# A conv block with its first convolution split by row parity, its second reading x1 directly, its statistics summed over DRAM, and its fp32 tiles issued by row tile

## The chip, the cores and the metric

One core of one Trainium2 chip. The metric is the device time of the whole program in microseconds (us). Engine names are those of the profile: PE (TensorE matmul), PEld (its weight loads), DVE (VectorE), ACT (ScalarE), POOL (GpSimd), SP (SyncE, which here only issues DMAs).

## The reference, cut to what matters

The input x is (8, 32, 128, 128) fp32: eight images of 32 channels.

```
q1, s1 = quantize(gn(x))            # GroupNorm over 16 groups; one absmax for the whole tensor
q2, s2 = quantize(weight)           # 32x32x3x3, integer values in [-127, 127]
x1 = x + conv3x3(q1, q2) * (s1*s2/127**2) + bias
h  = lrelu(instnorm(disco(gn(x1), weight1)))
x2 = x1 + lrelu(instnorm(disco(h, weight2)))
```

`disco` is a 3x3 convolution whose kernel is `einsum('oik,khw->oihw', w, PSI)`; PSI is zero in the corners, so five taps are left. Both GroupNorms and both InstanceNorms need sums over a whole image before the next convolution of that image may use them. The two disco convolutions run in fp32, the quantized one in fp16.

## The kernel before, in words

**Layout.** An image lies on 128 partitions: 32 channels times 4 bands of 32 rows. PSUM is used as one tensor `ring` of 8 banks: banks 0 to 3 take the first half (g = 0) of a convolution's output, banks 4 to 7 the second half. A half is 16 products per tap: PE is addressed as 4 by 4 tiles of 32x32, tile (r, c) taking band r of the input and writing chunk c (8 rows, of which half a chunk of 512 columns at a time) into bank r. `half` (L963 to L986) loops over taps, then over c, then over r:

```
for c in range(QUADS):
    for r in range(QUADS):
```

So a half of the first convolution (v = 0, nine taps, fp16) is 144 matmuls. A half of the second (v = 1) or third (v = 2) is 80; each of these is two matmul records and two weight loads in the trace, since the operands are fp32.

**Order of the work.** `ORDER` (L48 to L51) interleaves the three convolutions of different images on PE: (0, t+2), (1, t+1), (2, t) for t = 0 to 5, with three convolutions ahead of that and three behind. I call one turn of t an iteration. Each engine has its own list written out by hand, in program order, with semaphore waits between them; no engine passes over a waiting instruction.

**What each engine does for one image.** POOL scales and rounds x to int16 (`to_low`, L628), converts to fp16 (`to_q`, L635), adds the bias to the second copy of x (`add_bias`, L643), computes scale and shift of each norm (`normalise`, L572 to L577) and adds the result to x1 (`output`, L648). DVE adds the first convolution into x1 (`x1_add`, L817), takes the statistics (`x1_stats` L824, `conv_stats` L832), aggregates and spreads them (L724 and L838, L726 and L840), and aggregates the gathered moments (L734). ACT writes the normalised x1 into the padded tile `apad` (`make_a`, L451), copies PSUM out (`take`, L440 for the second convolution, L442 for the third), and applies norm and leaky ReLU (`make_h` L460, `norm_out` L468). PE also sums statistics across partitions: a small 128x128 matmul (`gather`, L917) placed inside the halves by `GATHERS`.

**Around a half.** `half` waits with `wait_pairs(v0, b0, g, 2)` until the four banks it overwrites have been read. The banks are read in pairs: statistics by DVE, then the copy by ACT.

**DMA.** SP issues all of them in one order (L300 to L390): loads of x in a first layout (`xa`) and again in a second (`xb`, L345), row halos inside SBUF (`band_halo` L317 and L318, `a_edges` L336 to L339), and stores (`store`, L358). `load_xb(0)` waits for POOL's rounding, since the copy overwrites the first x. At the end the order is store(B-3), h_edges(B-2), h_edges(B-1), store(B-2), store(B-1).

Of the kernel before, what the change touches and what calls it, by code (L numbers as in the profile page):

```python
# [27 lines left out]
TAPS9 = [(dy, dx) for dy in (0, -1, 1) for dx in (-1, 0, 1)]  # L28
# [17 lines left out]


# [6 lines left out]
GATHERS = {(0, 1, 1): [(5, "x1", 0)], (1, 0, 1): [(3, "x1", 1)], (0, 2, 1): [(5, "c1", 0)]}  # L54
for _t in range(B - 2):
    GATHERS[2, _t, 0] = [(3, "x1", _t + 2)]
    GATHERS[2, _t, 1] = [(3, "c1", _t + 1)]
for _t in range(B - 3):
    GATHERS[0, _t + 3, 1] = [(5, "c2", _t)]
GATHERS[1, B - 1, 1] = [(3, "c2", B - 3)]  # L60
GATHERS[2, B - 2, 0] = [(5, "c1", B - 1)]
GATHERS[2, B - 1, 1] = [(3, "c2", B - 2)]
GATHER_SET = {(s, n): 1 - g for (_, _, g), of in GATHERS.items() for _, s, n in of}
GATHER_SET["c2", B - 1] = 0
GATHER_COL = {"x": 0, "x1": 0, "c1": 64, "c2": 128}
X_GATHER_BANK = BANKS - 1
# [38 lines left out]
def conv_block_kernel(nc, xa_d, xb_d, w0_d, bias_d, w12_d, const_d, out_d):  # L105
    psi = disco_psi()
    with ExitStack() as ctx:
# [7 lines left out]

        xs = sb("xs", [P, 7 * COLS], F32)
        apad = [sb(f"apad{p}", [P, QUADS, CHUNK + 2, PITCH], F32) for p in range(2)]
        hpad = [sb(f"hpad{p}", [P, BAND + 2, PITCH], F32) for p in range(2)]
        qpad = sb("qpad", [P, BAND + 2, PITCH], F16)
        low = sb("low", [P, COLS], I16)  # L120
        w0t = sb("w0t", [P, 9, C], F16)
        w12t = sb("w12t", [P, 2, 5, C], F32)
        const = sb("const", [P, 2 * P + 3 * (GN_MEMBERS + IN_MEMBERS)], F32)
        single = sb("single", [P, 10], F32)
# [13 lines left out]
        spread = {s: sb(f"spread_{s}", [P, members[s], 3], F32) for s in STAGES}  # L138
        moments = {s: sb(f"moments_{s}", [P, 2], F32) for s in STAGES[1:]}
# [28 lines left out]
        w0 = staged(9 * C)  # L168
        w0_s = staged(9 * C)
        w_prod = staged(PRODUCTS * 2 * C)[0:C].rearrange("p (n v o) -> p n v o", n=PRODUCTS, v=2)  # L170

# [3 lines left out]

        def x_again(b):
            return slot(b - 6) if b >= 6 else slot(b)

        def x1_of(b):
            return slot(b - 6) if b >= 6 else slot(b)  # L180

        def c2_of(t):
            return slot(2) if t == B - 1 else slot(6)

        q_one = flat(apad[1]).bitcast(F16)[:, 0:(BAND + 2) * PITCH].rearrange("p (r c) -> p r c", c=PITCH)

        def low_of(b):
            return flat(hpad[b]).bitcast(I16)[:, 0:COLS] if b < 2 else low[:]
# [9 lines left out]
        def gather_bank(s, n):  # L198
            return QUADS * GATHER_SET[s, n]
# [7 lines left out]
        x_in_again = {b: sem(f"x_in_again{b}") for b in (6, 7)}  # L207
# [21 lines left out]
        a_border = sem("a_border")  # L229
        h_border = sem("h_border")  # L230
        stat_bn = {s: sem(f"stat_bn_{s}") for s in STAGES}
        stat_step = {s: sem(f"stat_step_{s}") for s in STAGES}
        spread_ready = {s: sem(f"spread_ready_{s}") for s in STAGES}
        spread_sums = sem("spread_sums")
        gathered = {s: sem(f"gathered_{s}") for s in STAGES}
        moments_ready = {s: sem(f"moments_ready_{s}") for s in STAGES}
        pool_step = {s: sem(f"pool_step_{s}") for s in STAGES}
        norm_ready = {s: sem(f"norm_ready_{s}") for s in STAGES}
        low_act = sem("low_act")
# [4 lines left out]
        a_halo = [sem(f"a_halo{p}") for p in range(2)]  # L244
        h_halo = [sem(f"h_halo{p}") for p in range(2)]
        biased_act = sem("biased_act")
        biased_pool = sem("biased_pool")
        a_ready = sem("a_ready")
# [4 lines left out]
        out_norm = sem("out_norm")  # L253
        out_pool = sem("out_pool")
        out_dve = sem("out_dve")
        stored_of = [sem(f"stored{t}") for t in range(3)]
        stored = sem("stored")

        def bands(tile):
# [40 lines left out]
        def _(sp):  # L300
# [69 lines left out]
            for t in range(B - 2):  # L370
# [5 lines left out]
                if t >= 1:  # L376
                    store(t - 1)
# [680 lines left out]
```

## Time and profile before

| | |
|---|---|
| median of 2 runs | 411.85 us (411.39 to 412.32) |
| the profiled execution, its own time | 409.37 us |
| its span, first to last instruction | 407.6 us |
| PE busy | 249.6 us (61%), 7528 matmuls |
| PEld busy | 148.9 us (37%) |
| DVE busy | 250.6 us (61%) |
| ACT busy | 218.3 us (54%) |
| POOL busy | 216.0 us (53%) |
| DMA | 61.39 MB, 17651 packets, 151 GB/s over the span |
| mean granted clock of TensorE | 0.911 |

How to read it. A busy share is an average over stages with different limits, so the time is read by stage. Matmuls are pipelined: one record spans the latency of its matmul, and many overlap. In a row, `x16` is the count, "[1.56 <-issue]" is the idle time ahead of it and what ended it; "issue" is time in which the engine waited for nothing that the profile shows. PEclk is the granted clock as a share of the full 2.4 GHz; it has two levels, 1.00 and 0.50.

### The profile page before, as it was taken

Reading aid. Unit: us, or ns where it says so; the run is one execution under the profiler, and the core shown is the slowest. Engines: PE = TensorE matmul, PEld = TensorE weight load, DVE = VectorE, ACT = ScalarE, POOL = GpSimd, SP = SyncE. Lnnn points to the kernel's source line nnn. Section 1 sums busy time; section 2 is a strip of 40 time slices with the busy share of each in tenths; the row PEclk is TensorE's granted clock in tenths of the full one; section 3 lists DMA queues with packets and bytes.
Section 4 is the critical chain, followed back from the end, with each engine's and each line's share of the span. In section 5 each row is a group of like instructions: output and inputs, shape, how many; then the busy total and the mean of one; then the engine's idle time right before and its main releaser. Section 6 shows DMA issues by size and latency. Waiting matters only on the chain.

```text
span 407.6 us, 16194 instructions
## 1 busy us (share of the span) xinstructions
PE 249.6 (61%) x7528; PEld 148.9 (37%) x7528; DVE 250.6 (61%) x379; ACT 218.3 (54%) x185; POOL 216.0 (53%) x238
## 2 busy tenths in 40 slices
PE   0000100434478798789659956997896999627910
PEld 0000100423344464456327543554554654303500
DVE  1839899445975674776636563749748755504374
ACT  1089993204034734863853584359468558806364
POOL 0299866092394451994848396469844640630000
PEclk9999999958869699999969996999999999958975
DMA  8999500046061260262892268233622222040027
GB/s 267 391 428 417 215 1 0 0 158 269 3 220 44 51 222 5 53 236 107 281 282 114 85 234 266 108 139 93 254 113 55 109 90 68 27 191 11 5 103 309
DMA packets 17651, 61.39 MB, mean 151 GB/s; under 512 B 3376, under 2 KB 12944, under 8 KB 13456
## 3 DMA queue, kind: packets, MB, share of 16 engines
q1 hardware_dynamic: 17584, 60.36, 40.7%
q8 instruction: 59, 0.97, 1.0%
q14 instruction: 8, 0.07, 0.0%
HBM read 38.34 MB, written 16.78 MB: 135 GB/s over the span
## 4 chain that ended last, share of the span: by engine, by line
PE 43%; DVE 17%; issue 11%; POOL 10%; ACT 9%; DMA 7%; SPq 1%; DVEq 0%; POOLq 0%; ACTq 0%
PE ring L979 41%; DVE amax L759 7%; DMA xs<-xb_dram 4%; ACT xs L442 3%; DVE bn_c L832 3%; DMA hpad<-w_dram 2%; POOL xs L648 2%; DVE xs L847 2%; PE ring L917 2%; POOL apad L597 2%; ACT hpad L460 2%; DVE xs L817 1%; DVE bn_c L739 1%; DVE bn_x L824 1%; ACT apad L451 1%
## 5 line engine op out<-in xcount | busy, mean ns | idle before, releaser
L832 DVE BATCH_NORM_STATS2 bn_c<-ring 128x6 f32<-128x512 f32 x128 | 79.6, 685 | 60.4 <-PE ring L979 60.4
L979 PE MATMUL ring<-hpad,w12t 32*32 32x512 f32 x2560 | 97.8, 609 | 15.1 <-DMA hpad<-hpad 11.5
L979 PE MATMUL ring<-apad,w12t 32*32 32x512 f32 x2560 | 96.8, 635 | 9.0 <-issue 4.7
L979 PEld LDWEIGHTS ring<-apad,w12t 32*32 32x32 f32 x2560 | 53.4, 106 | 46.4 <-issue 30.7
L979 PEld LDWEIGHTS ring<-hpad,w12t 32*32 32x32 f32 x2560 | 48.6, 103 | 45.4 <-issue 28.8
L979 PE MATMUL ring<-qpad,w0t 32*32 32x512 f16 x2016 | 43.1, 429 | 35.6 <-issue 15.4
L440 ACT COPY hpad<-ring 128x1024 f32<-128x1024 f32 x32 | 32.2, 1014 | 53.3 <-DVE bn_c L832 53.3
L648 POOL TENSOR_TENSOR xs<-xs 128x1024 f32<-128x1024 f32 x24 | 56.3, 2368 | 2.7 <-ACT xs L468 2.7
L442 ACT COPY xs<-ring 128x1024 f32<-128x1024 f32 x32 | 31.9, 1007 | 37.3 <-DVE bn_c L832 37.3
L817 DVE SCALAR_TENSOR_TENSOR xs<-ring,single,xs 128x1024 f32<-128x1024 f32 x32 | 39.7, 1279 | 18.6 <-PE ring L979 13.5
L451 ACT ACTIVATE apad<-xs,params 128x1536 f32<-128x1536 f32 (+1 forms) x24 | 36.6, 1534 | 17.1 <-POOL params L577 17.1
L572 POOL TENSOR_SCALAR var_eps<-moments_c 128x1 f32<-128x1 f32 x16 | 3.0, 190 | 79.6 <-DVE moments_c L734 79.3
L979 PEld LDWEIGHTS ring<-qpad,w0t 32*32 32x32 f16 x2016 | 27.4, 90 | 48.0 <-issue 20.4
L460 ACT ACTIVATE hpad<-hpad,params 128x1536 f32<-128x1536 f32 (+1 forms) x24 | 35.0, 1526 | 18.0 <-POOL params L577 18.0
L468 ACT ACTIVATE xs<-xs,params 128x1024 f32<-128x1024 f32 x32 | 37.1, 1230 | 9.9 <-POOL params L577 9.7
L824 DVE BATCH_NORM_STATS2 bn_x<-xs 128x6 f32<-128x512 f32 x64 | 39.8, 678 | 0.0
L643 POOL TENSOR_SCALAR xs<-xs,single 128x2048 f32<-128x2048 f32 x14 | 27.6, 1983 | 11.0 <-DMA xs<-xb_dram 11.0
L759 DVE TENSOR_REDUCE amax<-apad 128x1 f32<-128x4096 f32 (+1 forms) x7 | 26.3, 3788 | 6.9 <-POOL apad L597 6.9
L628 POOL TENSOR_SCALAR low<-xs,q_scale,q_shift 128x1024 int16<-128x1024 f32 x24 | 28.4, 1199 | 0.0
L635 POOL TENSOR_SCALAR qpad<-low 128x1024 f16<-128x1024 int16 x24 | 24.5, 1050 | 4.3 <-PE ring L979 4.3
L401 ACT ACTIVATE qpad<-xs 128x4096 f16<-128x4096 f32 x4 | 14.4, 3610 | 17.7 <-DMA xs<-xa_dram 17.7
L572 POOL TENSOR_SCALAR var_eps<-moments_x 128x1 f32<-128x1 f32 x8 | 1.5, 191 | 41.8 <-DVE moments_x L734 41.7
(87 smaller groups left out, 230.1 us busy)
## 6 DMA issues: line engine op xcount, KB each, us to landing
xs<-xa_dram SPq DMA_DIRECT2D x9, 2048.0 KB, 10.4
xs<-xb_dram SPq DMA_DIRECT2D x8, 2048.0 KB, 9.1
out_dram<-xs SPq DMA_DIRECT2D x14, 1024.0 KB, 4.1
apad<-apad SPq DMA_DIRECT2D x16, 192.0 KB, 2.8
hpad<-xa_dram SPq DMA_DIRECT2D x1, 2048.0 KB, 9.0
out_dram<-xs SPq DMA_DIRECT2D x4, 512.0 KB, 2.9
apad<-apad SPq DMA_DIRECT2D x16, 48.0 KB, 3.1
hpad<-hpad SPq DMA_DIRECT2D x16, 48.0 KB, 7.3
```

Source lines behind the costliest of these rows:

```text
L440: nc.scalar.copy(to, got.rearrange("p b (y c) -> p b y c", c=IMG)).then_inc(taken[1], 1)
L442: nc.scalar.copy(halves(c2_of(t), g, pair), got).then_inc(taken[2], 1)
L451: nc.scalar.activation(chunks(apad[b % 2])[:, :, ROW_SETS[n], :], rows4(x1_of(b))[:, :, ROW_SETS[n], :], ACT.Identity, bias=param(shift["x ...
L460: nc.scalar.activation(rows, rows, ACT.Prelu, bias=param(shift["c1"], t), scale=param(scale["c1"], t), alpha=SLOPE).then_inc(h_ready, 1)
L468: nc.scalar.activation(y, y, ACT.Prelu, bias=param(shift["c2"], t), scale=param(scale["c2"], t), alpha=SLOPE).then_inc(out_norm, 1)
L628: nc.gpsimd.tensor_scalar(piece(low_of(b), n), piece(source, n), q_scale[:, b:b + 1], q_shift[:, b:b + 1], ALU.mult, ALU.add).then_inc(low ...
L648: nc.gpsimd.tensor_tensor(x, x, piece(c2_of(t), n), ALU.add).then_inc(out_pool, 1)
L759: nc.vector.tensor_reduce(amax[:, n:n + 1], gn_tile(b)[:, c0:c1], AX.X, ALU.max, apply_absolute_value=True).then_inc(max_done, 1)
L817: nc.vector.scalar_tensor_tensor(x, pair_of(g, pair), dequant[:], x, ALU.mult, ALU.add).then_inc(taken[0], 1)
L824: ins = nc.vector.bn_stats(bn["x1"][:, QUADS * g + r, :], x1_of(b)[:, at:at + HCOLS])
L832: ins = nc.vector.bn_stats(bn[f"c{v}"][:, QUADS * g + k, :], ring[:, QUADS * g + k, :])
L979: ins = nc.tensor.matmul(ring[C * c:C * (c + 1), QUADS * g + r, :].rearrange("p (y x) -> p y x", x=IMG), w, window(v, b, r, c, g, dy, dx), ...
```

## The change

Seven things change together.

1. **First convolution by row parity.** x is laid out with (half image, row parity, channel) on the partitions. A tile is 64x32 (both parities of one half image as input), and there are 2 by 4 of them. Twelve packed taps replace nine: 96 matmuls a half instead of 144. `quantised` works a half in two parts p (output parity), each with its own bank pair, its own wait and its own semaphore increment; the halos are needed only for a part's last three taps.
2. **x1 as input of the second convolution.** x1 lives in one of five padded tiles (`live` and parts of `xs`). The scale of its GroupNorm goes into the weights (`scale_taps`, POOL) and the mean into the border (`frame`, DVE). `make_a` and `apad` are gone. A constant per channel that is left in the output is taken off by the InstanceNorm behind it.
3. **Bias on ACT** (`add_bias`), four pieces an image, instead of POOL.
4. **Sums over DRAM.** Except for three of the 24 (`BY_PE`), a statistic is written to DRAM and read back spread over the partitions, both by SP, and SP waits for the write before it issues the read.
5. **Bank pairs.** `bank_of` puts row tiles r and r+2 side by side; DVE and ACT read pairs (n, n+2).
6. **Order.** SP's, ACT's and DVE's lists are re-arranged; `load_xb(0)` and `(1)` now wait only for the maxima of the first GroupNorm; from image 5 on a load waits for the store of image b - 5; `h_edges(B-2)` stands ahead of `store(B-3)`. Loads and stores go in quarters, to and from padded rows.
7. **Tile order.** In `half`, r is the outer loop and c the inner.

The diff, cut to its core:

```diff
-GATHERS = {(0, 1, 1): [(5, "x1", 0)], (1, 0, 1): [(3, "x1", 1)], (0, 2, 1): [(5, "c1", 0)]}
...
+GATHERS = {(0, 1, 0): (6, "x1", 0), (2, B - 2, 0): (4, "c1", B - 1)}
+BY_PE = {("x1", 0), ("c1", B - 1), ("c2", B - 1)}
...
             def load_xb(b):
                 if b == 0:
+                    sp.wait_ge(max_done, 6)
+                elif b == 1:
+                    sp.wait_ge(max_done, 7)
+                elif b == 2:
                     sp.wait_ge(low_act, 2)
-                sp.wait_ge(low_pool, low_pool_count(b, 4) if b else 2)
-                sp.dma_start(x1_of(b), xb_d[b, :, :]).then_inc(xb_in[b], 16)
+                    sp.wait_ge(low_pool, low_pool_count(1, 4))
+                elif b < LIVE:
+                    sp.wait_ge(q_pool, 4 * (b - 2))
+                if b >= LIVE:
+                    sp.wait_ge(stored_of[b - LIVE], 16 * QUADS)
+                for n in BIAS_ORDER:
+                    sp.dma_start(inner(x1_of(b))[:, n], grid(xb_d[b, :, n * PIECE:(n + 1) * PIECE])
+                                 ).then_inc(xb_in[b], 16)
+
+            def write_share(s, b):
+                sp.wait_ge(stat_step[s], b + 1)
...
+                sp.dma_start(to, own_stat[s][:, 1:3]).then_inc(written[s], 16)
+
+            def read_share(s, b):
+                sp.wait_ge(written[s], 16 * shares(s, b))
+                if s == "x1":
+                    of = stat_d[s].rearrange("k f q e -> k (f q) e")
+                    for f in range(2):
+                        sp.dma_start(share[s][f:P:2, :, 1:3], of.unsqueeze(0).to_broadcast(
+                            [QUADS, C // 2, GN_MEMBERS, 2])).then_inc(shared[s], 16)
+                else:
+                    sp.dma_start(share[s][:, :, 1:3], stat_d[s].unsqueeze(0).to_broadcast(
+                        [QUADS, C, IN_MEMBERS, 2])).then_inc(shared[s], 16)
...
             for t in range(B - 2):
                 if t + 3 < B:
                     load_xb(t + 3)
...
                 h_edges(t)
+                if t >= 1:
+                    write_share("c2", t - 1)
+                    read_share("c2", t - 1)
+                x1_edges(t + 2)
                 if t + 3 < B:
                     q_edges(t + 3)
                 if t >= 1:
-                    store(t - 1)
...
+                    store(t - 1, 0)
+                write_share("x1", t + 2)
+                if t >= 1:
+                    store(t - 1, 1)
+                read_share("x1", t + 2)
+                write_share("c1", t + 1)
+                read_share("c1", t + 1)
+                if t >= 1:
+                    store(t - 1, 2)
+                    store(t - 1, 3)
+            write_share("c2", B - 3)
+            read_share("c2", B - 3)
             h_edges(B - 2)
+            for n in range(QUADS):
+                store(B - 3, n)
             h_edges(B - 1)
...
@@ ACT, one iteration
                 for n in range(3):
                     make_h(t, n)
+                take(1, t + 1, 0, 0)
+                take(1, t + 1, 0, 1)
                 if t >= 1:
                     for n in range(QUADS):
                         norm_out(t - 1, n)
-                for g in range(2):
-                    take(1, t + 1, g, 0)
-                    take(1, t + 1, g, 1)
+                take(1, t + 1, 1, 0)
+                take(1, t + 1, 1, 1)
+                if t + 3 < B:
+                    add_bias(t + 3)
                 take(2, t, 0, 0)
-                make_a(t + 2, 0)
                 take(2, t, 0, 1)
-                make_a(t + 2, 1)
@@ DVE, one iteration
                 x1_add(b, 0)
-                x1_stats(b, 0, 0)
+                x1_add(b, 1)
+                x1_stats(b, 0)
+                if t == 0:
+                    group_moments("c1", 0)
+                conv_stats(1, t + 1, 0)
                 if t >= 1:
                     group_moments("c2", t - 1)
...
+                x1_stats(b, 1)
+                own_of("x1", b)
                 conv_stats(1, t + 1, 1)
                 group_moments("x1", b)
+                frame(b)
                 conv_stats(2, t, 0)
                 group_moments("c1", t + 1)
@@ PE
+            def quantised(b, g):
+                for p in range(2):
+                    wait_set(0, b, g, p + 1)
...
+                    for near in (True, False):
...
+                        for dx in (0, -1, 1):
+                            tap = (3 * p + 1 + dx) * 2 + (0 if near else 1)
+                            for c in range(QUADS):
+                                m = 1 + 4 * QUADS * g + 4 * c + (0 if near else 2 * p - 1)
+                                for i in range(2):
+                                    q = slice(2 * C * i, 2 * C * (i + 1))
+                                    ins = nc.tensor.matmul(ring[C * c:C * (c + 1), bank_of(g, 2 * i + p), :]...
+                    ins.then_inc(conv_done[0], 1)
...
-                    for c in range(QUADS):
-                        for r in range(QUADS):
+                    for r in range(QUADS):
+                        for c in range(QUADS):
                             q = slice(C * r, C * (r + 1))
-                            w = w0t[q, k, :] if v == 0 else w12t[q, v - 1, k, :]
+                            w = w1s[b % 2][q, k, :] if v == 1 else w12t[q, 1, k, :]
```

## Rows read from the trace of the kernel before

**Rows 1.** Busy time by stage; columns as the first row names them, x is a count.

```profile
core 0: us, PE busy (x) PEld busy (x) DVE busy (x) ACT busy (x) POOL busy (x), PEclk, DMA share, GB/s
0.00:164.50 164.50, 67.64 (x1909) 43.06 (x1914) 106.78 (x146) 75.47 (x62) 87.07 (x116) 0.91 0.45 168
164.50:337.30 172.80, 145.10 (x4672) 86.91 (x4656) 112.18 (x185) 105.35 (x91) 115.59 (x107) 0.96 0.45 155
337.30:407.60 70.30, 36.83 (x968) 18.88 (x968) 31.61 (x48) 37.52 (x34) 13.30 (x16) 0.80 0.26 99
...
164.50:196.70 32.20, 28.41 (x957) 17.03 (x952) 23.17 (x37) 21.14 (x19) 25.05 (x24) 1.00 0.41 148
196.70:235.70 39.00, 30.12 (x956) 18.51 (x945) 21.98 (x38) 21.10 (x19) 25.07 (x24) 0.91 0.54 180
```

**Rows 2.** The chain of waits around 164 us: start us, us, what.

```profile
164.58 1.31 DVE bn_c L832 x2
...
169.44 1.36 PE ring L979 x80
```

**Rows 3.** Who waited for whom on PE: engine, line, releaser: us, times, longest.

```profile
PE ring L979 <- issue: 21.4, 12, 5.0
```

**Rows 4.** PE's timeline (start us, us, what); the last two by a shorter and longer cut.

```profile
128.81 2.41 PE L979 MATMUL ring<-qpad,w0t 32*32 32x512 f16 x143
...
369.69 5.54 PE L979 MATMUL ring<-hpad,w12t 32*32 32x512 f32 x160 [0.40 <-DVE moments_c L734]
...
290.03 0.72 PE L979 MATMUL ring<-apad,w12t 32*32 32x512 f32 x16 [1.56 <-issue]
...
290.03 1.15 PE L979 MATMUL ring<-apad,w12t 32*32 32x512 f32 x32 [1.56 <-issue]
```

**Rows 5.** Duration of all records of a line: ns min/median/max.

```profile
L979 PEld LDWEIGHTS ring<-hpad,w12t x2560: 101/104/172, 149.8 to 387.4; 32*32 32x32 f32 x197
L979 PE MATMUL ring<-hpad,w12t x2560: 584/590/1058, 149.8 to 387.8; 32*32 32x512 f32 x197
```

**Rows 6.** Groups by line on DVE, ACT and POOL: count, busy us, mean ns.

```profile
L832 DVE BATCH_NORM_STATS2 bn_c<-ring 128x6 f32<-128x512 f32 x128 | 79.6, 685 | 60.4 <-PE ring L979 60.4
L817 DVE SCALAR_TENSOR_TENSOR xs<-ring,single,xs 128x1024 f32<-128x1024 f32 x32 | 39.7, 1279 | 18.6 <-PE ring L979 13.5 <-ACT xs L478 5.0
...
L468 ACT ACTIVATE xs<-xs,params 128x1024 f32<-128x1024 f32 x32 | 37.1, 1230 | 9.9 <-POOL params L577 9.7
L451 ACT ACTIVATE apad<-xs,params 128x1536 f32<-128x1536 f32 x16 | 26.7, 1677 | 0.0
L478 ACT ACTIVATE xs<-xs,single 128x1024 f32<-128x1024 f32 x4 | 4.3, 1136 | 16.0 <-DMA xs<-xb_dram 16.0
...
L648 POOL TENSOR_TENSOR xs<-xs 128x1024 f32<-128x1024 f32 x24 | 56.3, 2368 | 2.7 <-ACT xs L468 2.7
L643 POOL TENSOR_SCALAR xs<-xs,single 128x2048 f32<-128x2048 f32 x14 | 27.6, 1983 | 11.0 <-DMA xs<-xb_dram 11.0
```

**Rows 7.** The chain of waits in the first stage.

```profile
86.19 8.22 DMA xs<-xb_dram
...
116.41 8.53 DMA xs<-xb_dram
125.04 3.93 POOL xs L643 x2
```

**Rows 8.** Timeline of the last stage, SP's stores and halos and PE behind them.

```profile
355.36 4.93 SPq L358 DMA_DIRECT2D out_dram<-xs  x2
...
364.68 4.07 PE L979 MATMUL ring<-hpad,w12t 32*32 32x512 f32 x64 [11.46 <-DMA hpad<-hpad]
```

**Rows 9.** DMA issues: engine, count, KB each, us from issue to landing.

```profile
xs<-xb_dram SPq DMA_DIRECT2D x8, 2048.0 KB, 9.1
...
hpad<-hpad SPq DMA_DIRECT2D x16, 48.0 KB, 7.3
...
single<-bias_dram SPq DMA_DIRECT2D x1, 0.5 KB, 2.1
```

More of the change, by code:

```diff
@@ L44 @@
 GN_ORDER = [0, 1, 2, 3, 4, 5, 6, 7]
+LIVE = 5
+TAPS_0 = 12
 ORDER = [(0, 0), (0, 1), (1, 0)]
@@ L295, in low_pool_count, with shares @@
             return 2 + 4 * (b - 1) + n
+        def shares(s, n):
+            return sum((s, m) not in BY_PE for m in range(n + 1))
         block = ctx.enter_context(nc.Block())
@@ L517, in _ @@
             take(1, z, 1, 1)
+            take(2, t, 0, 0)
             for n in range(3):
                 make_h(z, n)
-            for g in range(2):
-                take(2, t, g, 0)
-                take(2, t, g, 1)
+            take(2, t, 0, 1)
+            for n in range(2):
+                take(2, t, 1, n)
             take(2, z, 0, 0)
@@ new lines, in frame @@
+            def frame(b):
+                tile, mean = x1_of(b), moments["x1"][:, 0:1]
+                dve.wait_ge(moments_ready["x1"], b + 1)
+                if b == 0:
+                    dve.wait_ge(zeros_set, 1)
+                sides = tile[:, :, 1:1 + CHUNK, 0:PITCH:PITCH - 1]
+                nc.vector.tensor_scalar(sides, zeros[:, 0:QUADS * CHUNK * 2].rearrange(
+                    "p (r y s) -> p r y s", r=QUADS, s=2), mean, None, ALU.add)
+                nc.vector.tensor_scalar(tile[0:C, 0, 0, 1:1 + IMG], zeros[0:C], mean[0:C], None, ALU.add)
+                nc.vector.tensor_scalar(tile[P - C:P, QUADS - 1, CHUNK + 1, 1:1 + IMG], zeros[P - C:P], mean[P - C:P],
+                                        None, ALU.add).then_inc(frame_ready, 1)
@@ L914, in _, with gather @@
         def _(pe):
-            def gather(s, n, bank):
-                pe.wait_ge(spread_ready[s], n + 1)
-                nc.tensor.matmul(gather_out(s, bank), gather_w[s], spread[s][:].rearrange("p j e -> p (j e)"),
+            def gather(s, b):
+                pe.wait_ge(spread_ready[s], b + 1 - shares(s, b))
+                nc.tensor.matmul(gather_out(s, gather_bank(s)), gather_w[s], spread[s][:].rearrange("p j e -> p (j e)"),
                                  start=True, stop=True).then_inc(gathered[s], 1)
@@ L1054 @@
     out = nc.dram_tensor("out_dram", (B, P, COLS), F32, kind="ExternalOutput").ap()
-    conv_block_kernel(nc, *ins, out)
+    stat = {"x1": nc.dram_tensor("stat_x1", (C // 2, 2, QUADS, 2), F32, kind="Internal").ap()}
+    for s in ("c1", "c2"):
+        stat[s] = nc.dram_tensor(f"stat_{s}", (C, QUADS, 2), F32, kind="Internal").ap()
+    conv_block_kernel(nc, *ins, out, stat)
     r = run_bass_kernel_spmd(nc, [arrays], core_ids=[0])
```

523 lines of the change are left out of this document (262 added, 261 removed).

## The prediction

> **What bounds the kernel now.** I read the busy time by stage first [rows 1]. Cut at the ends of the third convolution, the span has three stages: 164.5 us up to the end of convolution 2 of image 0, 172.8 us for five iterations (34.6 each), and 70.3 us for the last three convolutions and the final output. In the middle stage PE is busy for 145.1 of 172.8 us. It is the engine with the least slack, but at 84% not the whole story. An undisturbed iteration takes 32.2 us, a disturbed one 39.0, at a mean clock of 0.91; of the five, two are of the second kind.
>
> An undisturbed iteration on PE is four fp32 halves of about 5.5 us, two fp16 halves of about 2.4 us [rows 4], and 32.2 - 22.2 - 4.8 = 5.2 us of waits and gathers. One wait comes back each time [rows 2]: convolution 2 ends, DVE's statistics start at 164.58, ACT copies two bank pairs, and only at 169.44 does the second half of convolution 0 start. The first half is worth 2.4 of these 4.9 us, so PE loses about 2.5. The disturbances are "issue" [rows 3]: 21.4 us in 12 waits, the longest 5.0, in which PE waited for nothing shown; the low clock follows them.
>
> In the first stage the path runs over the second copy of x: it lands 8.22 and 8.53 us after the chain turns to it, and POOL's bias comes behind that for 3.93 [rows 7]. In the last stage, PE waits 11.46 us for a halo, which SP could not issue because it stood behind two stores until 360.3 [rows 8].
>
> **The tile order of the fp32 halves.** I cost it at zero, and this needs an argument, since it is the part with the largest possible price. Sixteen first passes of a tap start and end within 0.72 us [rows 4]; one record lasts about 0.59 [rows 5], so all sixteen start within some 0.13 us, the fifth (same row tile as the first, another column tile) among them. In the long run, a half's 80 tiles take 5.54 us, that is 69 ns a tile. Both passes of the sixteen are over after 1.15 us [rows 4]; less the 0.13 of staggered starts, a tile lives 1.02 us. 1.02 over 0.069 gives 15 tiles in flight. So the rate is set by how many tiles are under way, not by which neighbours they are. Both orders come back to the same place after 16 tiles, so the sum is unchanged. What can appear is queueing of the loads at one row tile. The bounds: nothing, or one load of 104 ns exposed per tile [rows 5], 2560 tiles times (104 - 69) = 90 us, and with both loads exposed 2560 times (208 - 69) = 356 us. I take nothing, as the sixteen starts in 0.13 us are 8 ns apart and the two loads of each are in there too: loads clearly do not queue at their recorded length.
>
> The Trainium skill, TensorE: Matmul & The Clock Gate, section "The mechanism", says that a weight load overlaps matmuls in flight only when its row group differs. In the new order three of four loads follow a matmul of their own row group, so by that rule the change would be a large loss (the second rival). The trace speaks against its strict form: the fifth tile starts while the first of its row runs.
>
> **The other parts, by stage.** I lay out one iteration from the end of convolution 2 (time 0) with durations of this trace.
>
> *PE.* Convolution 0 goes from 144 to 96 matmuls a half, but on 8 places instead of 16, so each place does 12 instead of 9. If its time goes by instructions: 96 times 2.41/144 = 1.6 us. If by matmuls per place: at most 12 times 2.41/9 = 3.2. A 64x32 tile is nowhere in the trace. I take 2.6, nearer the second, since with half the places the places rather than the instructions should be full. Its two parts wait separately, with copies finished at about 2.4 and 3.7 us, so the second half runs on almost at once: +0.4 for both halves and -2.5. Of the other 2.7 us of waits I give 1.5 to the three gathers that go (an estimate). PE then needs 32.2 + 0.4 - 2.5 - 1.5 = 28.6 us, 28 with the rest of its waits shorter.
>
> *DVE.* It is busy 22 to 23 us an iteration now [rows 1]: 24 statistics of 0.655 (1.31 for two, [rows 2]) and four additions of 1.28. The additions become 8 of 512 columns (between 640, half of 1279, and 685, a statistic of that size [rows 6]; I take 0.66: +0.2), `frame` adds three small ones (0.7, estimated), the spreading goes: 23 to 24. *ACT.* loses `make_a` (1.25 + 2 times 1.68 = 4.6) and gains the bias (4 times 1.14 = 4.6): unchanged at 21. *POOL* loses the bias (2 times 1.98) [rows 6]. None of these exceeds PE.
>
> *Sums over DRAM.* This is what takes PE's place. The shortest landing is 2.1 us (0.5 KB), a 48 KB halo behind a load takes 7.3, a 2 MB load 9.1 [rows 9]. A sum costs a write and a read, one after the other: 4.5 us alone, 10 behind a load. Where DVE would not wait, it is free; where it does, everything behind it slips. DVE: four statistics and their aggregate to 2.9, additions to 8.2 (convolution 1 may start at 5.6, after the first two), x1's statistics to 10.7, convolution 1's first half ends at 11.1, its statistics at 13.6. Then `group_moments` of c2. SP has issued the load of 2 MB at about 3 to 5 us, once the store of image b - 5 has landed, and the write queues behind it: written at 14.5, read at 17. DVE loses 3.5. It goes on to 19.9, 22.8. Next come the moments of x1, whose write stands in SP's order behind the first quarter store. That one needs POOL's scale (18.3), ACT's 1.23 and POOL's 2.37 [rows 6]: 21.9. Write, second store at 24.3, read: 27.5. DVE loses another 4.7, frames until 28.3, takes statistics of convolution 2's first half to 30.8, the second to 33.5, adds until 36.8. Convolution 1 of the next iteration starts 36.8 - 5.6 = 31.2 us after this one. Iterations without a load that waits on a store (the first and last of the five) come to 28. Stage: 28 + 3 times 31.2 + 28 = 149.6. To that I add issue waits [rows 3]: with a third fewer instructions in the fp16 halves and 3 us of slack an iteration I keep a third of the 21.4, 7.5 (bounds 0 and 21). Stage: **157** instead of 172.8, **-16**.
>
> *First stage.* Bounds: nothing, or all of 8.22 + 8.53 + 3.93 = 20.7 us [rows 7]. The second copies of images 0 and 1 are loaded while DVE still takes maxima, and their bias is added while convolution 0 runs; `make_a` and its halo leave the path ahead of convolution 1. Against that: PE's gather for x1 of image 0 stands in its order ahead of a half of convolution 0 of image 1 and waits for both halves' statistics, and the sum of x1 of image 1 costs 4.5 us over DRAM. Another 3 us I leave for stretches at 1.2 GHz, the granted clock being 0.91 over this stage [rows 1]. So a little over half: -11.5, **153** us.
>
> *Last stage.* `h_edges` goes ahead of the stores, so the 11.46 us go, and the passes at half clock behind them come back up: 4.07 us for 64 records [rows 8] against 64/160 of 5.54 = 2.2 [rows 4]. New: PE waits for the moments of c1, which DVE takes only after the first half of convolution 2 (some 3 us, of which I count 1, as waits stand there already), and one more quarter of the output stands ahead of the last statistics (1.2, the length of ACT's quarter [rows 6]). 70.3 - 11.5 - 1.9 + 1 + 1.2 = **59** us.
>
> **Sum.** 153 + 157 + 59 = 369 us of span. The profiled execution ran 1.8 us longer than its span, and the median lies 2.5 above the profiled time: **373 us**.
>
> **Rivals.**
>
> *The sums over DRAM eat the whole middle.* If each small transfer takes the 7.3 us of a halo, not 2.1 to 2.5, two of them add 10 us to each chain, of which the slack takes half: 34 to 35 an iteration, as now. For it: SP carries 23 DMAs an iteration in one order, with waits for landings among them. Against: small packets otherwise land in 2 to 3. Only the ends gain: 411.85 - 24 = 388; it ends inside the same side. Chance 0.17.
>
> *Loads of one row tile queue* (the other side). Place: every tap of convolutions 1 and 2. Price: 2560 tiles times (s - 69 ns), s being the spacing of tiles of one row. The gain of 39 us is gone at s = 84 ns, and it is slower by 2% at 87. With one recorded load exposed (104 ns) the kernel takes 373 + 90 = 463 us, with two 729. For it: the loads' own 104 ns; a 32-column load occupies something of its row for some time. Against: the 8 ns starts above. Beside it stands the skill's rule named above. Chance 0.14.
>
> *PE alone sets the pace.* Stores and loads move out of the way, DVE does not wait: 28 us an iteration, 140 for the stage, 355 in all. Chance 0.15.
>
> *The new form of convolution 0 is slow*: 64x32 tiles whose loads (0.10 us [rows 5]) do not overlap, 155 us at most for 1536 matmuls. A quarter of that brings it to the old time within 2%. Chance 0.06.
>
> Forecast, 0.48.
>
> **How the numbers follow.** About 2% (8 us) is what can be told from no change. Faster by more: forecast, PE's pace, and nearly all of the DRAM case: **0.77**. Same: **0.09**, from the rest of the DRAM case and the slow tiles. Slower: **0.14**. The forecast's own range is 360 to 385 (iterations of 29 to 33, stage one 5 us either way). The range of 8 in 10 takes in PE's pace and the DRAM case: **351 to 401**.
>
> **What would show it.** In the changed profile: a half of convolution 1 or 2 at 5.5 us (tile order; above 6.8 the loads queue); a half of convolution 0 at 2.6; DVE's idle time ahead of the aggregates of the moments released by DMAs of the shares, 6 to 8 us an iteration; iterations of 31; convolution 1 of image 0 starting at 110; no PE wait of 11 us for a halo at the end. It is wrong if the fp32 halves are longer, or if PE shows more "issue" than 21 us.

## The result and the profile after

The changed kernel takes **439.75 us** (median of 11 runs, 437.14 to 443.42) against 410.29 (408.31 to 417.15, 10 runs) of the kernel before on the same chip: ratio **1.0719, 95% interval 1.0682 to 1.0757**, 7.2% slower. I had forecast 373 us, with 351 to 401 as the range: wrong, and on the other side.

Busy time by stage of the changed kernel, cut as in [rows 1] at the ends of convolution 2 (columns as there); the last two rows are the first and the third of the five iterations:

```profile
0.00:160.10 160.10, 64.96 (x1594) 38.00 (x1594) 104.83 (x158) 74.79 (x64) 74.95 (x101) 0.97 0.54 174
160.10:363.40 203.30, 155.64 (x4160) 76.42 (x4160) 110.84 (x205) 100.81 (x91) 92.29 (x96) 0.90 0.47 116
363.40:437.20 73.80, 37.99 (x964) 24.12 (x964) 34.66 (x55) 38.40 (x34) 16.98 (x23) 0.77 0.37 104
...
160.10:199.10 39.00, 30.39 (x832) 15.54 (x832) 22.32 (x41) 20.99 (x19) 18.48 (x20) 0.91 0.44 100
239.20:286.80 47.60, 32.12 (x832) 15.23 (x832) 22.13 (x41) 20.98 (x19) 20.63 (x21) 0.86 0.53 148
```

Against before: first stage -4.4, middle +30.5, last +3.5, together +29.6 us of span. In the middle every engine does its work in about the time that I had given it (DVE 22, ACT 21 us an iteration; PE a little over 31, at a lower clock, for my 28), and none fills the 36 to 48 us that an iteration takes. So no engine is the bound. What they wait for, and what SP waits for (engine, line, releaser: us in total, times, longest):

```profile
DVE moments_x L789 <- DMA share_x<-stat_x: 71.6, 7, 11.4
DVE moments_c L789 <- DMA share_c<-stat_c: 35.1, 14, 10.8
...
PE ring L1062 <- issue: 10.8, 14, 1.6
...
SPq L391 <- DMA stat_c<-own_stat_c: 47.5, 14, 7.0
SPq L388 <- DMA stat_x<-own_stat_x: 26.7, 7, 4.7
```

DVE stands still for 106.7 us of the whole span ahead of its aggregates until a sum is back from DRAM; 71.6 of it is ahead of x1's, from the second on 9.8 to 11.4 us each time. SP, which issues every transfer, stands still for 74.2 us, because the read-back of a sum waits on SP itself for its write, and all later stores, loads and halos stand behind.

One turn in the chain of waits, from the moments of c1 of one image to those of the next (start us, us, what):

```profile
205.66 0.21 DVE moments_c L789
205.87 2.37 DVE bn_c L903 x4
...
209.17 4.38 ACT hpad L516 x3
213.55 1.31 SPq L347
...
214.91 1.56 SPq L348
...
216.51 3.28 DMA stat_c<-own_stat_c
...
219.81 4.70 DMA share_c<-stat_c
...
224.53 0.22 DVE moments_c L789
...
226.06 1.25 ACT xs L524
...
227.39 2.20 POOL live L704
...
229.60 0.39 SPq L399
...
230.04 6.83 DMA stat_x<-own_stat_x
...
236.88 0.57 SPq L388
...
237.50 1.24 SPq L388
...
238.78 4.68 DMA stat_c<-own_stat_c
...
243.47 3.72 DMA share_c<-stat_c
...
247.22 0.22 DVE moments_c L789
```

This is the loop that sets the pace. DVE takes the last statistics of convolution 2 only behind the moments of c1, ACT's last copies stand behind these statistics, and h's norm behind the copies; SP issues h's halo, then the write of c2's sum of the image before; that sum comes back at 224.5; ACT and POOL make a quarter of the output; SP may store it and only then issues x1's write, which lands 6.83 us later behind that 512 KB store; SP reads it back, and then writes c1's sum. The turn takes 41.6 us. The five transfers of sums are 23.2 of them (3.28 + 4.70 + 6.83 + 4.68 + 3.72), SP's own issues 5.1, and the engines, with the gaps between the pieces, 13.3.

Three links are not data dependencies but only the order of a list: c2's sum ahead of x1's (in SP's list and in DVE's, where the moments of c2 stand ahead of x1's last statistics), the output quarter ahead of x1's write, and x1's write ahead of c1's (both SP's). The trace has c1's partial sums on DVE ready at 230.2, 8.5 us before their write is issued at 238.78.

### The profile page after: what moved, and what is told of

Read it like the earlier page. It is cut to its first block, busy times and chain, and to the rows that moved or that the text cites. A ratio compares the mean times of both kernels' runs of the same rounds, so it can differ in the third digit from the quotient of the medians.

```text
span 437.2 us, 14659 instructions
## 1 busy us (share of the span) xinstructions
PE 258.6 (59%) x6718; PEld 138.5 (32%) x6718; DVE 250.3 (57%) x418; ACT 214.0 (49%) x189; POOL 184.2 (42%) x220
## 2 busy tenths in 40 slices
DMA packets 96513, 59.11 MB, mean 135 GB/s; under 512 B 20164, under 2 KB 95268, under 8 KB 95268
## 4 chain that ended last, share of the span: by engine, by line
DMA 35%; DVE 22%; POOL 16%; issue 9%; PE 7%; SPq 6%; ACT 4%; DVEq 0%; POOLq 0%; ACTq 0%
DMA stat_c<-own_stat_c 11%; DMA share_c<-stat_c 11%; DMA stat_x<-own_stat_x 9%; DVE amax L827 7%; PE ring L1062 5%; DVE bn_c L903 5%; POOL xs L691 3%; SPq L388 3%; POOL qpad L698 3%; DMA hpad<-w_dram 2%; DVE bn_x L893 2%; DMA share_x<-stat_x 2%; POOL hpad L691 2%; DVE live L883 2%; POOL live L658 2%
## 5 line engine op out<-in xcount | busy, mean ns | idle before, releaser
L903 DVE BATCH_NORM_STATS2 bn_c<-ring 128x6 f32<-128x512 f32 x128 | 79.1, 680 | 29.2 <-PE ring L1062 29.0
L1025 PE MATMUL ring<-qpad,w0t 64*32 64x512 f16 x1344 | 53.7, 483 | 42.6 <-ACT c2one L503 17.7
L1062 PE MATMUL ring<-xs,w1s 32*32 32x512 f32 x1280 | 49.0, 625 | 10.9 <-ACT xs L503 7.4
L503 ACT COPY hpad<-ring 128x1024 f32<-128x1024 f32 x32 | 31.6, 1009 | 40.7 <-DVE bn_c L903 40.7
L619 POOL TENSOR_SCALAR var_eps<-moments_c 128x1 f32<-128x1 f32 x16 | 3.1, 192 | 111.3 <-DVE moments_c L789 102.5
L1062 PE MATMUL ring<-live,w1s 32*32 32x512 f32 x1280 | 46.5, 598 | 3.1 <-issue 3.1
L1025 PEld LDWEIGHTS ring<-qpad,w0t 64*32 64x32 f16 x1344 | 21.6, 113 | 76.8 <-ACT c2one L503 21.7
L789 DVE BATCH_NORM_AGGREGATE moments_x<-share_x 128x2 f32<-128x24 f32 x7 | 1.8, 264 | 71.6 <-DMA share_x<-stat_x 71.6
L1062 PEld LDWEIGHTS ring<-xs,w1s 32*32 32x32 f32 x1280 | 25.9, 105 | 32.8 <-issue 15.3
L1062 PEld LDWEIGHTS ring<-live,w1s 32*32 32x32 f32 x1280 | 25.2, 103 | 22.5 <-issue 14.2
L691 POOL TENSOR_SCALAR xs<-xs,q_scale,q_shift 128x1024 int16<-128x1024 f32 x22 | 26.4, 1200 | 1.8
L524 ACT ACTIVATE c2one<-c2one,params 128x1024 f32<-128x1024 f32 x16 | 18.5, 1229 | 17.3 <-POOL params L628 17.3
L827 DVE TENSOR_REDUCE amax<-live 128x1 f32<-128x4096 f32 x5 | 22.0, 4393 | 8.2 <-POOL live L658 8.2
L524 ACT ACTIVATE xs<-xs,params 128x1024 f32<-128x1024 f32 x16 | 18.5, 1229 | 11.4 <-POOL params L628 11.4
```

Of the source, the lines that this page charges most:

```text
L503: nc.scalar.copy(to, pair_of(g, n)).then_inc(taken[v], 1)
L524: nc.scalar.activation(y, y, ACT.Prelu, bias=param(shift["c2"], t), scale=param(scale["c2"], t), alpha=SLOPE).then_inc(out_norm, 1)
L691: nc.gpsimd.tensor_scalar(low_of(b, n), piece(source, n), q_scale[:, b:b + 1], q_shift[:, b:b + 1], ALU.mult, ALU.add).then_inc(low_pool, 1)
L827: nc.vector.tensor_reduce(amax[:, n:n + 1], gn_tile(b)[:, c0:c1], AX.X, ALU.max, apply_absolute_value=True).then_inc(max_done, 1)
L903: ins = nc.vector.bn_stats(bn[f"c{v}"][:, QUADS * g + k, :], ring[:, bank_of(g, k), :])
L1025: ins = nc.tensor.matmul(ring[C * c:C * (c + 1), bank_of(g, 2 * i + p), :].rearrange("p (y x) -> p y x", x=IMG), w0t[q, tap, :], q_of(b)[q ...
```

## The experiments

The experiments ran in three rounds, each on a chip of its own, on which the kernel before took 411.08 us (e1 to e4), 411.0 (e5 to e8) and 412.83 (f1 to f4). Differences between kernels of different rounds are therefore given by the medians, and by the ratios to the kernel before where these say something else.

**1. Tile order alone.** The two loops over tiles swapped back in the changed kernel (e1), and swapped in the kernel before (e2).

```diff
-                    for r in range(QUADS):
-                        for c in range(QUADS):
+                    for c in range(QUADS):
+                        for r in range(QUADS):
```

> The changed kernel with the fp32 tiles back in column order (c outer, r inner), all else as changed. If the number of tiles in flight sets the pace, nothing moves: 437 to 443 us, halves of 5.5 us either way. If the loads of one row tile queue, this kernel is faster than the changed one by over 10 us.

> The kernel before with the tile order alone changed (row tile by row tile in all three convolutions, the fp16 one too). If tiles in flight set the pace: 408 to 414 us. If loads of one row tile queue: over 430. A third possibility is that only the fp16 halves (2.4 us, set by instructions) grow; 5 iterations and 8 images would show it as a few us.

e1: 440.62 us (438.49 to 442.78), 1.0779 (1.0691 to 1.0868) of before, against 1.0719 as changed. e2: 412.61 us, 1.0052 (1.001 to 1.0094). A half of 80 fp32 tiles (160 passes) of convolution 2 in the changed kernel, on PE's timeline:

```profile
357.82 5.54 PE L1062 MATMUL ring<-hpad,w12t 32*32 32x512 f32 x160 [0.59 <-ACT hpad L503]
```

To the hundredth this is the 5.54 of [rows 4]. The tile order has no part in the 7% that shows. In the old kernel row order costs half a per cent (interval 0.1 to 0.9). The loads of the same half:

```profile
357.82 0.24 PEld L1062 LDWEIGHTS ring<-hpad,w12t 32*32 32x32 f32 x32 [1.50 <-ACT hpad L503]
```

The 32 loads of the first sixteen tiles (two a tile) begin and end within 0.24 us. The first matmul, which starts at 357.82 as well, lasts about 0.6, and the tiles 2 to 4 are of its own row tile: their loads do not wait for it.

**2. All sums over DRAM removed (e3).** The writes and reads of the shares go, and the moments are taken from each partition's own statistics: what is left out is the sum over the members of a group, for 21 of the 24 sums.

```diff
-                    dve.wait_ge(shared[s], (32 if s == "x1" else 16) * shares(s, b))
-                    of = share[s][:].rearrange("p j e -> p (j e)")
+                    dve.wait_ge(stat_step[s], b + 1)
+                    of = own_stat[s][:]
```

> The changed kernel without the 21 sums over DRAM: no write, no read; each moment is aggregated from the partition's own statistic instead, so the cross-partition sum is left out. Theory A (the two landings of each sum, 8 us instead of the 4.5 of my prediction, all in SP's one order, are what holds the iteration at 40 us): iterations of 28 to 30 and 360 to 378 us. Rival B (the padded 512 byte rows of loads and stores, the new form of convolution 0 or the clock hold it): above 400 us. The ACT and POOL waits for params should shrink from 100 us on POOL to under 60.

364.19 us (362.43 to 368.01), 0.894 (0.8829 to 0.9052). Its stages:

```profile
0.00:153.70 153.70, 64.84 (x1602) 38.80 (x1610) 108.72 (x168) 76.78 (x66) 78.20 (x109) 0.92 0.59 189
153.70:301.60 147.90, 138.86 (x4172) 77.37 (x4175) 122.97 (x205) 100.22 (x91) 92.53 (x95) 1.00 0.56 154
301.60:360.60 59.00, 34.45 (x966) 23.09 (x952) 30.38 (x46) 36.06 (x32) 13.16 (x18) 0.82 0.41 121
```

76 us go with 21 sums, 55 of them in the middle. PE is then busy for 138.9 of 147.9 us there at full clock: it is the bound, as my list of its work had it (28 an iteration; measured 29.6). The padded rows, the new form of convolution 0 and the clock, which were the rival here, are no cause of the long iterations. POOL's wait for the moments of c1 and c2, which I had expected to fall from 102.5 to under 60 us, is still 82.9: POOL waits for work there, and is not the bound.

**3. SP's list reordered (e4).** Both writes first, then both reads, then the four stores.

```diff
-                if t >= 1:
-                    store(t - 1, 0)
                 write_share("x1", t + 2)
-                if t >= 1:
-                    store(t - 1, 1)
-                read_share("x1", t + 2)
                 write_share("c1", t + 1)
+                read_share("x1", t + 2)
                 read_share("c1", t + 1)
                 if t >= 1:
-                    store(t - 1, 2)
-                    store(t - 1, 3)
+                    for n in range(QUADS):
+                        store(t - 1, n)
```

> The changed kernel with SP's order alone changed: the writes of x1's and c1's statistics, then both reads, then the four stores, instead of stores and shares in turn. Theory A with its detail (the write of x1 lands 6 us after its issue because a 512 KB store stands ahead of it, and c1's write waits for x1's): x1's moments come about 5 us earlier and c1's about 8, so 5 to 8 us less in each of five iterations: 400 to 415 us. If the order in SP's queue does not matter and only the landing times do: 430 to 440.

418.99 us (415.25 to 422.61), 1.0219 (1.0111 to 1.0327): 21 us less than the changed kernel, with the same transfers, and just outside the 400 to 415 that I had expected.

```profile
160.20:349.70 189.50, 150.93 (x4161) 77.80 (x4160) 113.85 (x212) 100.80 (x92) 94.19 (x100) 0.93 0.48 122
349.70:417.00 67.30, 37.51 (x966) 23.27 (x964) 31.02 (x49) 38.31 (x34) 15.02 (x20) 0.77 0.43 122
```

The middle gives 13.8 and the last stage 6.5. Of the loss of 29.5 us, 21 go with the place of the sums in SP's list; but with the better order it is still no gain. The place changes their length too:

```profile
233.85 0.27 DVE L785 BATCH_NORM_AGGREGATE moments_x<-share_x 128x2 f32<-128x24 f32 x1 [6.51 <-DMA share_x<-stat_x]
```

This sum of x1 is issued at 224.62, without a store ahead of it, and is on DVE 9.2 us later instead of 11.6. How much of the 21 us is the shorter sum and how much the waits behind it is not separated.

**4. All sums on PE (e5).** The 21 sums come from gathers on PE, as the other three do in the changed kernel, and the moments of c2 are taken ahead of convolution 1's statistics; everything is computed. GATHER_SET picks a PSUM bank for each sum, BY_PE holds all 24, and SP's writes and reads are gone. GATHERS says in which half a gather stands, and after how many of its taps.

```diff
-GATHERS = {(0, 1, 0): (6, "x1", 0), (2, B - 2, 0): (4, "c1", B - 1)}
-BY_PE = {("x1", 0), ("c1", B - 1), ("c2", B - 1)}
+GATHERS = {(0, 1, 0): (6, "x1", 0), (1, 0, 1): (3, "x1", 1), (1, 1, 0): (2, "c1", 0)}
+for _t in range(B - 2):
+    GATHERS[2, _t, 0] = (3, "x1", _t + 2)
+    GATHERS[2, _t, 1] = (5, "c1", _t + 1)
+    if _t >= 1:
+        GATHERS[1, _t + 1, 0] = (2, "c2", _t - 1)
...
-                conv_stats(1, t + 1, 0)
                 if t >= 1:
                     group_moments("c2", t - 1)
+                conv_stats(1, t + 1, 0)
```

> The changed kernel with all 24 sums back on PE (gathers inside the halves, as the kernel before does it), no DMA for statistics; the moments of c2 are taken ahead of the statistics of convolution 1. Everything is computed. Theory A: close to the kernel without sums (364 us) plus some 1.5 us of gathers an iteration: 365 to 380 us. Rival: the gathers bring new waits for bank pairs into PE's stream and take the gain: 385 to 405 us.

**373.79 us** (371.47 to 375.7), 0.9112 (0.906 to 0.9164): it is faster than both kernels. Against the changed kernel 66 us go, with the sums over DRAM in the main; what the other place of c2's moments in DVE's list is worth in it is not separated.

```profile
0.00:155.40 155.40, 65.87 (x1601) 37.46 (x1601) 109.77 (x170) 76.68 (x66) 76.26 (x104) 0.98 0.59 187
155.40:312.10 156.70, 145.76 (x4194) 82.95 (x4191) 130.27 (x220) 100.42 (x91) 94.59 (x97) 0.99 0.52 147
312.10:373.90 61.80, 37.06 (x970) 22.33 (x970) 30.33 (x49) 36.21 (x32) 13.64 (x19) 0.80 0.37 110
```

Such a gather is 0.40 us of PE (two records), with DVE's spreading beside it; three of them an iteration cost 156.7 - 147.9 = 8.8 us in the middle stage against none at all (e3), 1.8 an iteration, where over DRAM they cost 55.4.

**5. One kind of sum at a time removed (e6: x1, e7: c1, e8: c2).** As in e3, for one kind; what is left out is the sum over the members for that kind.

```diff
+                elif s == "x1":
+                    dve.wait_ge(stat_step[s], b + 1)
+                    of = own_stat[s][:]
```

> The changed kernel without the sums of x1 over DRAM alone (seven of 21; each moment of x1 comes from the partition's own statistic, so that cross-partition sum is left out). If the three sums of an iteration lie one behind the other on one loop through SP, taking one away saves its own length each time (write 6 behind a store, read 4): 10 us in five iterations, 390 to 400 us. If they are independent waits of which the longest counts, less than 3 us an iteration: 425 to 437.

> The changed kernel without the sums of c1 over DRAM alone (left out in the same way). One loop: its write and read are 8 us, 395 to 410 us. Independent waits: 425 to 440.

> The changed kernel without the sums of c2 over DRAM alone (left out in the same way). One loop: its write and read are 8 us, 395 to 410 us. Independent waits: 425 to 440. If the three savings together are well over the 76 us that all three give (440 - 364), they were in series on a loop that another bound (PE or DVE at 28 to 30 us an iteration) ends.

x1: 396.34 us, 0.968 (0.9625 to 0.9735), 43 less than the changed kernel. c1: 425.32, 1.039 (1.0335 to 1.0446), 14 less. c2: 412.2, 1.0038 (0.9996 to 1.008), 28 less. Only x1 came out where one loop of three sums would have put it (390 to 400). c2 missed its range (395 to 410) by 2 us, and c1 (395 to 410 as well) came out in the range of independent waits (425 to 440). With c1's sums gone, DVE waits for x1's as long as before:

```profile
DVE moments_x L792 <- DMA share_x<-stat_x: 70.6, 7, 11.7
```

Together the three give 85 us where all at once give 76. Waits that run beside each other would save little one by one, since the next takes its place, and would add up to far less than the whole. So the three lie in a row in part. But none gives its whole length: a seventh of each saving is 6.2, 2.1 and 3.9 us a sum, for the 11.6, 8.4 and 8.0 that these sums take in the turn above. Which wait takes the place of a sum that is gone stays open. x1's, which stands behind a store, is the dearest.

**6. The halo ahead of the stores, in the kernel before (f1).**

```diff
-            store(B - 3)
             h_edges(B - 2)
+            store(B - 3)
             h_edges(B - 1)
```

> The kernel before with one part of the change alone: the halo DMAs of the next-to-last image are issued ahead of the two stores of image 5 (h_edges(B-2) ahead of store(B-3)). My prediction put 11.5 + 1.9 us on this. If the halo wait was the bound there: 396 to 401 us. Rival: the next wait in line (PE on ACT's copies, or the moments of c1) takes its place: 404 to 410.

403.44 us (402.57 to 404.56), 0.9773 (0.9745 to 0.9801): 9.4 us, between the 396 to 401 of a halo that alone is the bound and the 404 to 410 of a next wait in its place. The timeline shows the 11.46 us of [rows 8] gone, and part of it back at the next wait:

```profile
351.72 5.69 PE L979 MATMUL ring<-hpad,w12t 32*32 32x512 f32 x159
...
369.61 3.23 PE L979 MATMUL ring<-hpad,w12t 32*32 32x512 f32 x48 [5.70 <-ACT xs L442]
...
352.71 9.36 POOL L648 TENSOR_TENSOR xs<-xs 128x1024 f32<-128x1024 f32 x4 [1.36 <-ACT xs L468]
...
363.39 4.36 ACT L460 ACTIVATE hpad<-hpad,params 128x1024 f32<-128x1024 f32 x3 [5.55 <-POOL params L577]
```

The half that waits for ACT's copies of a bank now waits 5.70 us, where the trace of the kernel before has 1.86: it starts at 369.61 instead of 377.08, 7.5 us earlier, while the half ahead of it starts 11.3 us earlier (358.38 instead of 369.69). ACT makes these copies behind h's norm, and the norm waits 5.55 us for POOL's scale. The moments for it are there at 358.23, but POOL adds the output until 362.07 (last two rows).

**7. The round trips without their users (f2).** The kernel of e5, and SP issues all 21 writes and reads with their waits as in the changed kernel, of a constant; nobody waits for them but SP. SP's list is that of the changed kernel; each read waits besides for the reads before it, SP waits for the last ones at the end, and the writes carry a constant:

```diff
-                sp.dma_start(to, own_stat[s][:, 1:3]).then_inc(written[s], 16)
+                sp.dma_start(to, const[:, 0:2]).then_inc(written[s], 16)
```

> The kernel with all sums on PE (374 us), with the 21 writes and reads of the changed kernel issued by SP all the same, at their places in its order and with its waits for the writes; they carry constants and nobody uses what they bring. If only the engines that wait for a sum pay for it: 372 to 380 us. If SP's order pays too (halos, loads and stores behind a wait for a write): 385 to 410 us.

404.12 us (400.53 to 404.68), 0.9769 (0.9731 to 0.9808): 30 us over e5 by the medians, 27 by the ratios. SP's waits for writes are those of the changed kernel (first fence, as above); what they delay is on PE's timeline (second):

```profile
SPq L402 <- DMA stat_c<-const: 47.1, 14, 7.6
SPq L399 <- DMA stat_x<-const: 27.6, 7, 4.9
```

```profile
254.58 9.13 PE L1078 MATMUL ring<-hpad,w12t 32*32 32x512 f32 x224 [7.90 <-DMA hpad<-hpad]
...
292.83 10.27 PE L1078 MATMUL ring<-hpad,w12t 32*32 32x512 f32 x224 [6.32 <-DMA hpad<-hpad]
```

PE waits for h's halo, an ordinary transfer that SP comes to late. Of the 66 us between e5 and the changed kernel, 27 to 30 are this: round trips in SP's list that no engine waits for. The other 36 to 39 need the engines' waits for sums. Whether any of the 27 to 30 is the transfers' own load on the DMA engines is not separated.

**8. Tile order where PE is the bound (f3)**: e5 with the loops swapped as in e1.

> The kernel with all sums on PE with the fp32 tiles in column order. Here PE is the bound (iterations of 30 us), so a difference between the orders would show at its full size: per ns of tile spacing 2.6 us. Tiles in flight set the pace: 371 to 377 us, within 0.5% of the row order. Loads of one row queue a little: up to 5 us faster than row order.

375.35 us (371.92 to 377.24), 0.9085 (0.905 to 0.912), against e5's 0.9112 (0.906 to 0.9164) on another chip. The intervals overlap, and here PE has little slack that could hide a difference (145.8 of 156.7 us busy in e5's middle stage).

**9. The second copies of images 0 and 1 as late as before (f4)**: e5 with their loads behind the low parts again, and in the old order with the halos.

```diff
                 if b == 0:
-                    sp.wait_ge(max_done, 6)
+                    sp.wait_ge(low_act, 2)
+                    sp.wait_ge(low_pool, 2)
                 elif b == 1:
-                    sp.wait_ge(max_done, 7)
+                    sp.wait_ge(low_pool, low_pool_count(1, 4))
...
-            load_xb(0)
-            load_xb(1)
             q_edges(0)
+            load_xb(0)
             q_edges(1)
+            load_xb(1)
```

> The kernel with all sums on PE, but with the second copies of images 0 and 1 loaded as late as in the kernel before (behind the rounding of x instead of behind the maxima). If the early load carries most of the gain of the first stage (convolution 2 of image 0 ends at 155 instead of 164.5): 380 to 384 us. If the bias chain was hidden: 373 to 376.

Four runs of 378.17, 382.1, 383.9 and 385.16 us, median 383.0, 0.9293 (0.9258 to 0.9329). That is 9 us more than e5 by the medians and 7 by the ratios, but the runs spread over 7 us, and by the spans of the profiled runs it is only 2.4 (376.3 against 373.9; the one profiled here is the fastest of the four). Convolution 2 of image 0 ends 5.7 us later (161.1 against 155.4). So the early copies are worth about 6 in the first stage; their worth in the whole stays open between 2 and 9.

## Why the prediction was wrong, by its own steps

**The tile order at zero: right.** 5.54 us a half in either order, and three pairs of kernels, of which only the one in the kernel before differs beyond its interval, by 0.5% (e1, e2, f3). The argument from the spacing of sixteen starts held, and the rival that loads of one row tile queue is refuted. The rule of the Trainium skill, TensorE: Matmul & The Clock Gate, section "The mechanism", that a load overlaps matmuls in flight only if the row group differs, does not describe these tiles: in the row order three of four loads are of the row tile of a matmul in flight, and 32 loads are through in 0.24 us (e1) all the same.

**Convolution 0's half at 2.6 us: right.** 96 matmuls on 8 places: the row's 96 matmuls span 2.80 us from the first start to the last end, and in the trace the last of the first 48 ends 1.31 ahead of the last of all, which makes 2.6 for the half. The slow 64x32 form (last rival) is refuted.

```profile
98.25 2.80 PE L1025 MATMUL ring<-c2one,w0t 64*32 64x512 f16 x96
```

**The budgets of PE, DVE, ACT and the issue waits: right within 2 us an iteration.** DVE's 22 (I had 23 to 24) and ACT's 21 us stand in the iteration rows. In e3 an iteration takes 29.2, 29.2, 32.4, 29.5 and 27.6 us where I had 28 for PE. The "issue" waits of PE's matmuls in convolutions fell from 21.4 [rows 3] to 11.8 us (I had kept 7.5), and are 7.8 in e3.

**The sums over DRAM: the step that failed.** "A sum costs a write and a read, one after the other: 4.5 us alone, 10 behind a load." Its size is wrong, and so is the place in which the layout of the iteration puts it.

*Its size.* I had taken the 2.1 us landing of the bias [rows 9], one load of 0.5 KB at the very start. The chain shows 3.28 and 4.68 us for a write, 6.83 for the one behind a store, and 4.70 and 3.72 for the read: 8.0 and 8.4 us for a sum of c2 or c1, and 11.6 for x1's, issued at 230.04 and on DVE at 241.63. A transfer took 4.6 us in the mean, between the two rows that I had, 2.1 and the 7.3 of the 48 KB halo that I kept for the rival. Neither of them is the price. Nor was it the load in front: the two iterations of the middle in which no load waits for a store, and which I had at 28 us, took 39.0 and 36.2.

*Its place, the larger part.* I laid out one iteration and asked of each sum whether DVE would have to wait: a slip of 3.5 and one of 4.7 us, 8.2 an iteration. The sum of c1 does not stand in that layout at all: it was put at nothing without a reason, and takes 8.4 of the 41.6 us of the turn. And I stopped at the end of one iteration and did not follow SP's list on into the next, as a path of its own. A read that waits on SP for its write holds everything behind it: 74.2 us in all. By that the sums of three images became one loop: c2's, then the output quarter, then x1's, then c1's, then h and its halo, then the next c2's. That loop takes 41.6 us; I should have added up each turn of SP's list with its waits before I laid out DVE's. e4 prices the order at 21 us, f2 the round trips in SP's list alone at 27 to 30, and e6 to e8 show that the sums are in a row in part.

The first rival, sums eating the middle, had the mechanism and 7.3 us a transfer, but assumed that the slack takes half and stopped at 34 to 35 us an iteration and 388 us. An iteration takes 40.7. It ended on the wrong side with a price a transfer above the measured 4.6, because the series was missed there as well, and its chance of 0.17 was far too low with an unmeasured operation used 21 times.

**The first stage, 153 us: wrong by 7.** 153.7 without sums (e3): the sum of my terms was right, and again the price of DRAM was not. Convolution 1 of image 0 starts at 113.63 (I had 110). The sum of x1 of image 1 ends in the first row here; its wait is 6.83 us.

```profile
129.51 0.26 DVE L789 BATCH_NORM_AGGREGATE moments_x<-share_x 128x2 f32<-128x24 f32 x1 [6.83 <-DMA share_x<-stat_x]
...
366.14 0.26 DVE L789 BATCH_NORM_AGGREGATE moments_x<-share_x 128x2 f32<-128x24 f32 x1 [10.65 <-DMA share_x<-stat_x]
...
370.80 13.14 PE L1062 MATMUL ring<-xs,w1s 32*32 32x512 f32 x316 [7.44 <-ACT xs L503]
```

**The last stage, 59 us: measured 73.8.** The halo's wait is gone as forecast, but the stage begins while DVE waits 10.65 us for the last x1 sum (second row). DVE's statistics and ACT's copies come behind it, so PE stands for the first 7.44 us of the stage (third row). I had not counted that there. 59.0 without the sums (e3), 61.8 with them on PE. The term for the halo, 11.5 + 1.9, was too large: the same edit gives 9.4 in the kernel before (f1), as POOL's scale, and by it the copies of ACT, are late next.

**The total.** My stages were 153, 149.6 + 7.5 = 157 and 59, with 3 times 3.2 = 9.6 us of DVE's waits for sums in the middle one; e3, without sums, shows 153.7, 147.9 and 59.0. e5, with sums that don't hold the queue, takes 373.79 us for a forecast of 373, but that agreement is partly luck: it has 8.8 us for gathers where I had 9.6 for waits. The rival in which PE alone sets the pace, 355 us, comes out at 364 (e3), and only with no sum at all. What the prediction got right is the redesign without its sums; what it got wrong is one operation that no row of before showed, at about half its size and, with 9.6 us of the middle stage against 55.4, a sixth of its effect.

## What to carry to other kernels

Where one engine issues all transfers and also waits for landings, its list is a path like any other: add up one turn of it, with each wait at its measured length, before laying out the engines, and look for pairs (write, wait, read back) that hold up unrelated transfers. Close the turn: the slack of a wait within one iteration says little when the end of the turn is what starts the next. Here three small sums were cheaper on PE, 1.8 us an iteration, than through DRAM and back, 11 us for the same three. An operation that no row shows has no price yet: the shortest landing was less than half of it, and the halo's landing more than half as much again.

## What the runs showed of the hardware

- In the turn shown, a write of 1 KB to DRAM lands in 3.3 to 4.7 us, 6.8 just behind a 512 KB store on the same queue, and the read of 4 KB takes another 3.7 to 4.7. In e4, with no store ahead, the write of x1 issued at 224.62 has landed by 228.25, when its read is issued. The Trainium skill, DMA: Bandwidth & Descriptors, section "Anatomy of one DMA — SWDGE (gpsimd) path", gives some 2.0 us of fixed cost for a transfer on GpSimd's path. The small transfers here are SP's and took 1.6 times that and more; no run here has one on GpSimd's path.
- There are many more packets than before: 17651 before, 96513 in the changed kernel and 79293 in e3, in the last two nearly all of them under 2 KB. No run takes them away by themselves; e3 has them and comes within 2 us of each stage that I had added up without a price for them (the 9.6 us of waits for sums left out).
- 32x32 fp32 tiles run at 69 ns each whichever neighbour is next; 64x32 fp16 tiles of 512 columns at 27 ns (2.6 us for 96).
- The granted clock was lower where PE waited more: 0.90 over the middle stage with the sums, 1.00 and 0.99 in e3 and e5, where PE hardly stops. PE's busy time there is 155.6 us against 138.9 in e3 for the same matmuls, so the waits cost more than their own length.
